# Layer 3 of a graph network on one core: which engine scales the second halves, how inverse deviations are grouped, and where softplus stands

### What is the reference?

```python
def _L3_gnn_ref(h, edge_feat, dist, src, dst, W1, b1, W2, b2, W3, b3):
    ...
    msg = h[src] * edge_feat * bf * cut
    node_h = jax.ops.segment_prod(msg, dst, num_segments=N)
    return _ssp(node_h @ W3 + b3)          # _ssp(x) = softplus(x) - log(2)
...
x = _layernorm(x + _L3_gnn_ref(x, ...), axis=-1)
```

### Which lines change?

ScalarE takes the inverse deviations of an even group and the odd one behind it together, in one Ln and one Exp over both (two of each where the second is the partial last group). ScalarE scales every even group instead of every fourth, one group later than before; VectorE scales the odd ones. The softplus of the edge stream moves from ahead of the step's first dense place to ahead of its second, and the edge norm's inverse from the second to the fourth.

```diff
--- before.py
+++ after.py
@@ -2148,20 +2148,21 @@
     def sem(name):
         return semaphore("h2_" + name)
 
+    groups = sh["full"] + (sh["tail_t"] > 0)
     h, y2 = sb("h", [128, SECOND_SLOTS, NT, D]), sb("y2", [128, SECOND_SLOTS, NT, D])
     squares = sb("squares", [128, NT, D])
     power, log, inv = (sb(k, [128, LOADS, NT]) for k in ("power", "log", "inv"))
     banks = [ctx.enter_context(nc.psum_tensor(f"h2_bank{k}", [128, 512], F32)) for k in range(SECOND_BANKS)]
     h_in = [sem(f"h_in{k}") for k in range(SECOND_SLOTS)]
-    u2_made, power_made, log_made, inv_made, first_made, rest_made = (
-        sem(k) for k in ("u2_made", "power_made", "log_made", "inv_made", "first_made", "rest_made"))
+    u2_made, power_made, log_made, inv_made, even_made, odd_made = (
+        sem(k) for k in ("u2_made", "power_made", "log_made", "inv_made", "even_made", "odd_made"))
 
     def scaled(engine, i):
 
-        if i % 4 == 0:
-            engine.wait_ge(first_made, i // 4 + 1)
+        if i % 2 == 0:
+            engine.wait_ge(even_made, i // 2 + 1)
         else:
-            engine.wait_ge(rest_made, i - i // 4)
+            engine.wait_ge(odd_made, i // 2 + 1)
 
     def sync(sp):
         def load(i, k, r, size):
@@ -2208,16 +2209,26 @@
 
         def inverse(i, k, r, size):
             p, t = size
+            alone = i % 2 == 0 and i == groups - 1
+            if i % 2 == 0 and not alone:
+                return
             act.wait_ge(power_made, i + 1)
             if i >= LOADS:
                 scaled(act, i - LOADS)
-            act.activation(log[0:p, k, 0:t], power[0:p, k, 0:t], ACT.Ln, bias=c["ln_eps"][0:p, :], scale=1.0 / D) \
-                .then_inc(log_made, 1)
+                if not alone:
+                    scaled(act, i - LOADS - 1)
+            parts = [(slice(k, k + 1), size, 1)]
+            if not alone:
+                parts = [(slice(k - 1, k + 1), size, 2)] if size == (128, NT) else [(slice(k - 1, k), (128, NT), 1), *parts]
+            for slots, (p, t), made in parts:
+                act.activation(log[0:p, slots, 0:t], power[0:p, slots, 0:t], ACT.Ln, bias=c["ln_eps"][0:p, :],
+                               scale=1.0 / D).then_inc(log_made, made)
             act.wait_ge(log_made, i + 1)
-            act.activation(inv[0:p, k, 0:t], log[0:p, k, 0:t], ACT.Exp, scale=-0.5).then_inc(inv_made, 1)
-
-        def scale_fourth(i, k, r, size):
-            if i % 4:
+            for slots, (p, t), made in parts:
+                act.activation(inv[0:p, slots, 0:t], log[0:p, slots, 0:t], ACT.Exp, scale=-0.5).then_inc(inv_made, made)
+
+        def scale_even(i, k, r, size):
+            if i % 2:
                 return
             p, t = size
             slot = i % SECOND_SLOTS
@@ -2227,12 +2238,12 @@
             for j in range(t):
                 last = act.activation(y2[0:p, slot, j, :], banks[i % SECOND_BANKS][0:p, j * D:(j + 1) * D], ACT.Copy,
                                       scale=inv[0:p, k, j:j + 1])
-            last.then_inc(first_made, 1)
-        return [(4, measure), (5, inverse), (6, scale_fourth)], None
+            last.then_inc(even_made, 1)
+        return [(4, measure), (5, inverse), (7, scale_even)], None
 
     def vector(dve):
-        def scale_rest(i, k, r, size):
-            if i % 4 == 0:
+        def scale_odd(i, k, r, size):
+            if i % 2 == 0:
                 return
             p, t = size
             slot = i % SECOND_SLOTS
@@ -2242,8 +2253,8 @@
             for j in range(t):
                 last = dve.tensor_scalar(y2[0:p, slot, j, :], banks[i % SECOND_BANKS][0:p, j * D:(j + 1) * D],
                                          inv[0:p, k, j:j + 1], None, ALU.mult)
-            last.then_inc(rest_made, 1)
-        return [(11, scale_rest)], None
+            last.then_inc(odd_made, 1)
+        return [(11, scale_odd)], None
     return {"sync": sync, "tensor": tensor, "scalar": scalar, "vector": vector}
 
 
@@ -2372,7 +2383,7 @@
 
         def inverse(g, k, r, tiles):
             norm_inverse(norm, act, g, k % 2, 128, tiles)
-        return [(0, softplus, 0), (1, inverse, 1)], None
+        return [(0, softplus, 1), (1, inverse, 3)], None
 
     def vector(dve):
         dve.tensor_scalar(store[:, :], o["store_at"][:, :], 2.0, 1.0, ALU.mult, ALU.add).then_inc(doubled, 1)
```

### What did one profiled run look like?

The page is one execution under the profiler, slowest core; times in us unless marked ns, Lnnn a source line. Parts: engine busy times, 40 slices in busy tenths (PEclk is TensorE's granted clock), DMA queues, the critical chain, the costliest instruction groups (busy, mean ns, idle before and its releaser), DMA issues. The chain is left out here.

```text
span 2312.2 us, 35245 instructions
## 1 busy us (share of the span) xinstructions
PE 1445.2 (63%) x8142; PEld 1095.8 (47%) x8275; DVE 1611.9 (70%) x5772; ACT 1280.5 (55%) x4370; POOL 1368.0 (59%) x1376
## 2 busy tenths in 40 slices
PE   0299999978846566537774217787699436676300
PEld 0188888858822222236663106777456223344100
DVE  8578888868938999979997544555488448888400
ACT  0088888875534554539996216777422137777400
POOL 2577777746767787400001776777456577775276
PEclk9999999989967887759997558988899767777655
DMA  7278878866611111117774327877433168888211
GB/s 251 100 204 236 237 231 235 238 180 175 192 54 43 45 43 44 26 46 243 246 245 151 96 72 255 259 250 251 136 96 103 62 191 241 254 252 243 86 45 37
DMA packets 331158, 369.61 MB, mean 160 GB/s; under 512 B 39287, under 2 KB 224740, under 8 KB 330609
## 3 DMA queue, kind: packets, MB, share of 16 engines
q1 hardware_dynamic: 290224, 286.90, 39.9%
q0 software_dynamic: 40768, 80.87, 12.7%
HBM read 210.02 MB, written 160.50 MB: 160 GB/s over the span
## 5 line engine op out<-in xcount | busy, mean ns | idle before, releaser
L1893 POOL DMA_INDIRECT x<-e_y,by_end_store_at x98 | 96.5, 985 | 329.1 <-DVE e_y L686 301.4
L1064 ACT ACTIVATE d_y<-d_u,d_shift,d_norm_inv 128x128 f32<-128x128 f32 x586 | 243.9, 479 | 0.0
L662 DVE BATCH_NORM_STATS2 d_norm_stats<-d_u 128x6 f32<-128x128 f32 (+1 forms) x782 | 170.5, 281 | 6.8
L2031 POOL DMA_INDIRECT h<-e_y,by_start_store_at x98 | 101.8, 1039 | 81.1 <-issue 43.0
L1084 DVE SCALAR_TENSOR_TENSOR d_u<-d_summed,d_x 128x512 f32<-128x512 f32 x196 | 131.9, 673 | 23.0 <-PE d_summed L1030 13.8
L2309 POOL DMA_INDIRECT e_xa<-h,by_end_own_at x98 | 109.3, 1115 | 55.1 <-issue 35.2
L2323 POOL DMA_INDIRECT last<-e_y,e_store x98 | 96.4, 983 | 76.4 <-DMA last<-h_y 46.9
L1050 ACT ACTIVATE d_x_t<-d_turned 128x512 f32<-128x512 f32 x196 | 114.0, 581 | 49.8 <-PE d_turned L1018 49.6
L1556 POOL DMA_INDIRECT at_xa<-x,by_end_own_at x98 | 117.3, 1197 | 40.7 <-issue 29.2
L1372 POOL DMA_INDIRECT x<-e_y,by_end_store_at x98 | 97.1, 991 | 65.9 <-DVE e_y L686 35.1
L1556 POOL DMA_INDIRECT at_xb<-x,by_end_other_at x98 | 113.9, 1162 | 29.9 <-issue 29.9
(11 more groups left out here) (446 smaller groups left out, 5159.8 us busy)
## 6 DMA issues: line engine op xcount, KB each, us to landing
d_x<-x SPq DMA_DIRECT2D x291, 256.0 KB
x<-d_y SPq DMA_DIRECT2D x194, 256.0 KB, 3.0
h<-d_y SPq DMA_DIRECT2D x97, 256.0 KB, 3.2
h_h<-h SPq DMA_DIRECT2D x97, 256.0 KB, 4.8
last<-h_y SPq DMA_DIRECT2D x97, 256.0 KB
edge_table<-so_table SPq DMA_DIRECT2D x2, 3234.0 KB
so_table<-edge_attr SPq DMA_DIRECT2D x2, 3136.0 KB
own_ends<-p_own SPq DMA_DIRECT2D x24, 256.0 KB, 2.9
```

The costliest lines, as they stand in the source:

```text
L662: last = dve.bn_stats(nm["stats"][0:p, s, j, :], rows[:, j, :])
L1064: last = act.activation(y[0:p, s, j, 0:128], u[0:p, s, j, :], ACT.Identity, scale=norm["inv"][0:p, s, j:j + 1], bias=shift[0:p, s, j:j + 1])
```

### What were the times without the change?

| what | value |
| --- | --- |
| time before, median of three (range) | 2316.54 us (2311.86 to 2319.73) |
| the profiled execution: its own time, span in the trace | 2314.12 us, 2312.2 us |
| last stage: first gather, first dense work of VectorE | 1842.97 us, 1889.77 us |
| last gather starts, first final scatter starts | 2126.56 us, 2174.46 us |
| one step, from one e_message to the next | 2008.60 to 2020.62 us |
| 1950 to 2000 us, busy: PE, DVE, ACT, POOL | 32.94, 42.12, 38.72, 36.54 us of 50 |
| the same stretch: granted clock, DMA share, GB/s | 0.79, 0.87, 260 |

### Faster or slower?

The kernel now needs 0.91% less time.

The changed kernel takes 2295.3 us, median of four runs (2290.64 to 2295.35), against 2314.8 us (2311.86 to 2319.73): the ratio is 0.9909 with a 95% interval of 0.9886 to 0.9931, so it is faster by about 0.9%. The profiled execution is the fastest of the four: it took 2290.64 us, its span 2288.8 us, and the other three lie 4.7 us above it.

The account below looks back on a forecast made before the run. The prediction took GpSimd's gathers to bound the changed step at about 11.3 us. Some 14 us up to the last gather and 4 us behind it gave 2316.5 - 18 = 2298.5 us, predicted as 2299 us, range 2288 to 2309 us.

Parts of the forecast that it names:

- A ring paces the kernel before, no engine is full: Edge steps before the change: a loop of waits through three engines sets 12.0 us a step, with no engine full.
- The engines' own work comes to 9.3 and 9.1 us, the ring alone would allow 9.5 us: Changed steps: ScalarE's work near 9.3 us, VectorE's about 9.1 us; the loop of waits alone would allow about 9.5 us.
- GpSimd doesn't follow, a step can't fall below 11.3 us: Steps with gathers: GpSimd's eight gathers hold a step at about 11.3 us; the last gather starts some 14 us earlier.
- Behind the last gather two or three steps shorten by 2 us each, 4 us: Two or three steps without gathers, behind the last gather: 2 us shorter each, 4 us more; the final scatter keeps its length.
- TensorE's wait for a bank behind softplus might close a ring of 12.4 us: Fourth dense group on TensorE: strongest way to a slower end, 21 steps costing 8 us, 2325 us; slower by over 0.3%: 0.05.

### Why was the prediction right, and which of its terms were off?

The prediction was 2299 us, 17.5 us less than before; measured were 2295.3 us, 19.5 us less in the medians. Short names: e_message, e_u and e_z are VectorE's edge instructions (the first of a step, and the last sums behind a projection); e_turned is TensorE's transpose of e_message's rows.

**The main cause.** ScalarE took softplus, which waits for a projection, ahead of the inverse deviation that VectorE needed to go on. That order closed a ring: projection, softplus, squares, inverse deviation, scaling, product and scan, one more scaling and e_z, next projection, 12.0 us a step. TensorE's wait at its last link, in the kernel before, 1900 to 2150 us:

```profile
PE e_out_ps L2344 <- DVE e_z L2415: 17.4, 21, 1.0
```

The change puts a dense group ahead of softplus. With only the two edge parts of ScalarE moved (softplus and the edge norm's inverse), one changed line, the kernel took 2292.5 us against 2317.4 us, a ratio of 0.989; the whole change had 0.991. In the kernel before ScalarE stood idle 2.6 us a step for the projection and VectorE then 1.7 us for the inverse deviation; with the two parts moved alone the second wait was gone, and GpSimd's gathers, 1.30 us apart, set the pace instead. Which of the two parts counts was not run apart; that it is softplus is read from these waits. Everything else in the change, with softplus left where it was, gave 2310.5 us, a ratio of 0.998.

**"A ring paces the kernel before, no engine is full": right.** With half of GpSimd's gathers taken away, a step of the kernel before stayed at 11.95 us, and the waits for the projection and for the inverse deviation stayed too, 2.7 and 1.8 us a step.

**"The engines' own work comes to 9.3 and 9.1 us, the ring alone would allow 9.5 us": right in size.** With half the gathers taken away from the changed kernel a step took 9.48 us, with instructions of ScalarE under way for 9.2 us of it and of VectorE for 8.9 us. So it is ScalarE's own work that holds this step; how far the ring alone would let it come is not shown.

**"GpSimd doesn't follow, a step can't fall below 11.3 us": right in kind, off in size.** Gathers do set the pace of the changed kernel: a step took 10.64 us with eight gathers and 9.48 us with four and the same bytes. But the floor is 10.6 and not 11.3 us. The prediction took GpSimd's time in the kernel before, less its wait, for its own need. A part of it was a stall that the ring itself caused. In the kernel before GpSimd's groups began at the same place of every step, released when VectorE had made e_u, so that in most steps the seventh gather started 0.3 to 0.5 us into VectorE's scan and took 1.6 to 1.8 us instead of 1.00 us. In the changed kernel the gathers run free of the step, and the excess beyond 1.0 us a gather fell from about 0.6 to about 0.2 us a step. GpSimd, 1900 to 2100 us, in the kernel before (17 groups of gathers) and in the changed one (nearly 19):

```profile
L2309 POOL DMA_INDIRECT e_xa<-h,by_end_own_at x68 | 77.3, 1136 | 33.5 <-DVE e_u L2420 17.7 <-issue 15.8
L2309 POOL DMA_INDIRECT e_xb<-h,by_end_other_at x68 | 68.6, 1009 | 22.2 <-issue 21.9 <-DVE e_u L2420 0.3
```

```profile
L2320 POOL DMA_INDIRECT e_xa<-h,by_end_own_at x75 | 77.4, 1032 | 24.2 <-issue 22.3 <-DVE e_u L2431 2.0
L2320 POOL DMA_INDIRECT e_xb<-h,by_end_other_at x74 | 75.8, 1025 | 23.1 <-issue 20.7 <-DVE e_u L2431 2.4
```

Eight times the 1.30 us spacing, plus 0.2 us, is 10.6 us, and 10.64 us was measured (10.73 us over the last 18 steps). The stall makes up 0.4 of the 0.7 us by which the term was too large, and 0.1 us came from a step taken as 12.0 us where the mean was 11.92; the rest is not accounted for. This term was to give 14 us up to the last gather; it gave 21.9 us (283.6 to 261.7 us from the first to the last gather).

**"Behind the last gather two or three steps shorten by 2 us each, 4 us": near in sum, wrong in place.** From the last gather to the first final scatter 47.9 us became 42.6 us, 5.3 us less. But all of it lies ahead of the last e_message (13.6 to 7.9 us, as the gathers no longer run so far ahead); from there to the scatter it was 34.3 us before and 34.7 us after. There the first step did shorten, from 11.8 to 9.9 us (e_message to the last e_times), but the 12.7 us from there to the last e_u became 14.0 us, and the 9.8 us from it to the scatter 10.8 us. VectorE waits for inverse deviations there, up to 2.95 us, where the kernel before had waits up to 2.03 us. The timeline of VectorE in the changed kernel shows two of these waits:

```profile
2129.85 1.12 DVE L2254 TENSOR_SCALAR h_y<-h_bank,h_inv 128x128 f32<-128x128 f32 x4 [2.02 <-ACT h_inv L2228]
...
2138.71 1.13 DVE L2254 TENSOR_SCALAR h_y<-h_bank,h_inv 128x128 f32<-128x128 f32 x4 [2.95 <-ACT h_inv L2228]
```

With the two edge parts moved alone this stretch took 31.5 us, and with pairs and even scaling alone 35.9 us, so it is these two that lengthen it, by 1.6 to 3.2 us; whether by the pairing or by ScalarE's added scaling is not shown. On top of the move they take 0.36 us off each of 19 steps, about 7 us, and give about 3 us back in the tail. More than half of the 0.36 us is again the gathers' stall: with the move alone the excess was 0.46 us a step, with the whole change 0.23 us. In the medians nothing of them can be told from zero on top of the move (2292.5 us without them, 2295.3 us with them, and the intervals of the two ratios overlap).

**"TensorE's wait for a bank behind softplus might close a ring of 12.4 us": it did not.** The wait exists, 21.9 us over 250 us, at most 1.7 us at a time. But with half the gathers gone a step of the changed kernel took 9.48 us with this wait in it, so it never held the step anywhere near 12 us.

**The total** came out close in part by luck. The terms were to give 18 us; in the two profiled executions the last stage gave 27.2 us, half as much again. Of these, 3.75 us went ahead of the stage, where the code is the same and the first gather stood anywhere from 1843.0 to 1849.1 us in the six profiles. And the profiled execution of the changed kernel lay 4.7 us below the median of its four, that of the kernel before 0.7 us below its own. So the spans differ by 23.4 us and the medians by 19.5 us. What the stage took in the executions without a profile is not known.

### What carries over to other kernels?

Where two streams share an in-order engine, look at which instruction stands behind the one that waits: what a third engine needs should be ahead of the wait, and moving one entry of a schedule can be worth more than taking work off the engines. When an engine's pace in a locked step is to serve as the floor of a faster one, build it from the free spacing of its instructions (here 8 x 1.30 us) and not from the step less its wait, since the lock may hold stalls that vanish with it. Leave room above it: the stalls that stayed were worth 0.2 us a step in the changed kernel and 0.5 us with the two edge parts moved alone. Take the next engine's floor off the gain first: here the other engines would have allowed 9.5 us, and the gathers let the step come to 10.6 us.

### What did the runs show of the hardware?

**A gather is held up by some VectorE instructions and not by others.** In the kernel before, between 1888 and 2108 us, each gather was put beside the VectorE instruction that was under way when it started. Beside the scan, whose two large operands lie in SBUF, 18 gathers started: 13 that started 0.3 to 0.5 us into it took 1.60 to 1.79 us, and 5 that started 1.1 us into it, near its end, took 1.00 us. Beside e_message, which reads two SBUF tiles, 5 took 1.19 us in the mean; beside e_u, which does too, one took 1.40 us in the changed kernel. Beside instructions with one tile from SBUF or with one operand from PSUM (e_times, e_restart, e_z, h_y, e_y) and beside an idle VectorE none took more than 1.02 us; in the changed kernel some beside e_y took up to 1.10 us. A delayed gather ends 0.8 to 0.9 us behind the end of the VectorE instruction. In the timelines of VectorE and GpSimd in the kernel before:

```profile
1963.22 1.28 DVE L2405 TENSOR_TENSOR_SCAN e_product<-e_times,e_product,e_restart 128x512 f32<-128x512 f32 x1
```

```profile
1962.21 1.00 POOL L2309 DMA_INDIRECT e_xb<-h,by_end_other_at  x1 [0.30 <-issue]
1963.52 1.79 POOL L2309 DMA_INDIRECT e_xa<-h,by_end_own_at  x1 [0.30 <-issue]
1965.61 1.00 POOL L2309 DMA_INDIRECT e_xb<-h,by_end_other_at  x1 [0.31 <-issue]
```
